# Sorted phases: class membership, counts, ranks and positions ahead of the gates' values, scatters three to nine steps sooner

**Trace summary.** How to read it: one execution, slowest core, us unless ns; L and a number is a source line. 1 busy time by engine, 2 the same in 40 slices (tenths; PEclk the granted TensorE clock), 3 DMA queues, 4 the chain that set the end, 5 groups by cost and what they waited for, 6 DMA issues and landing times.

```text
span 622.5 us, 11145 instructions
## 1 busy us (share of the span) xinstructions
PE 591.6 (95%) x3284; PEld 495.8 (80%) x3284; DVE 477.5 (77%) x1081; ACT 507.7 (82%) x982; POOL 394.8 (63%) x404
## 2 busy tenths in 40 slices
PE   8899999999999999999999999899999999899993
PEld 8678887878878888788878888687888888677882
DVE  6997966699977998689977998559775776566673
ACT  4898788888897889878897889678897889778882
POOL 6656478353884568653884568657785568586254
PEclk9999999999999999999999999899999999999997
DMA  8311025755967689666966889567977789889961
GB/s 229 113 35 35 2 101 141 233 221 208 354 239 248 262 308 365 208 230 254 360 241 212 292 314 364 171 242 261 332 292 233 278 314 375 257 249 324 351 228 38
DMA packets 74009, 148.01 MB, mean 238 GB/s; under 512 B 8743, under 2 KB 42718, under 8 KB 69470
## 3 DMA queue, kind: packets, MB, share of 16 engines
q1 hardware_dynamic: 66116, 135.17, 61.4%
q0 software_dynamic: 7360, 11.87, 6.7%
q10 hardware_dynamic: 474, 0.28, 0.2%
HBM read 37.42 MB, written 13.14 MB: 81 GB/s over the span
## 4 chain that ended last, share of the span: by engine, by line
PE 55%; POOL 16%; DVE 12%; DMA 7%; issue 6%; ACT 1%; POOLq 1%; DVEq 0%; SPq 0%; ACTq 0%
POOL sorted_rows L877 9%; PE z L1576 8%; PE y L1603 8%; PE y L1600 7%; PE y L1601 7%; PE z L1586 7%; PE z L1583 7%; POOL state L857 5%; PE spare L1498 4%; DVE h_lo L1395 4%; DMA rows<-sorted_rows 2%; PE misc L1520 2%; DMA w_job<-w_all 2%; DMA sorted_rows<-rows,position_i 2%; PE misc L1519 2%
## 5 line engine op out<-in xcount | busy, mean ns | idle before, releaser
L1395 DVE TENSOR_TENSOR h_lo<-z,h_hi 128x512 fp32r<-128x512 f32 (+1 forms) x432 | 250.3, 591 | 79.8 <-ACT h_hi L1042 77.7
L1040 ACT ACTIVATE z<-z,w_job 128x512 f32<-128x512 f32 (+1 forms) x368 | 213.2, 579 | 55.0 <-PE z L1586 43.7
L1042 ACT CAST h_hi<-z 128x512 fp32r<-128x512 f32 (+1 forms) x432 | 222.1, 514 | 13.7
L857 POOL TENSOR_TENSOR state<-state,weighted 128x512 f32<-128x512 f32 (+1 forms) x90 | 108.2, 1203 | 78.4 <-DVE weighted L1320 77.2
L1576 PE MATMUL z<-cur_hi,w_job 128*128 128x512 f32 (+2 forms) x368 | 137.2, 373 | 2.1 <-DMA w_job<-w_all 2.0
L1603 PE MATMUL y<-h_lo,w_job 128*128 128x512 f32 (+1 forms) x368 | 130.2, 354 | 5.3 <-DVE h_lo L1395 4.9
L1600 PE MATMUL y<-h_hi,w_job 128*128 128x512 f32 (+1 forms) x368 | 128.8, 350 | 0.0
L1583 PE MATMUL z<-cur_hi,w_job 128*128 128x512 f32 (+2 forms) x368 | 128.8, 350 | 0.0
L1586 PE MATMUL z<-cur_lo,w_job 128*128 128x512 f32 (+2 forms) x368 | 128.7, 350 | 0.0
L1601 PE MATMUL y<-h_hi,w_job 128*128 128x512 f32 (+1 forms) x368 | 128.5, 349 | 0.0
L877 POOL DMA_INDIRECT sorted_rows<-rows,position_i x96 | 101.9, 1061 | 31.8 <-issue 16.6
(11 more groups left out here) (177 smaller groups left out, 786.1 us busy)
## 6 DMA issues: line engine op xcount, KB each, us to landing
w_job<-w_all SPq DMA_DIRECT2D x35, 1026.5 KB, 5.5
w_job<-w_all SPq DMA_DIRECT2D x57, 514.5 KB, 5.4
w_job<-w_all SPq DMA_DIRECT2D x57, 512.0 KB, 5.3
gate_bc<-gate_rows SPq DMA_DIRECT2D x71, 256.0 KB
rows<-sorted_rows SPq DMA_DIRECT2D x24, 266.0 KB, 4.7
gate_bc<-gate_rows SPq DMA_DIRECT2D x37, 128.0 KB
sorted_rows<-rows,position_i POOLq DMA_INDIRECT x96
rows<-wide_rows SPq DMA_DIRECT2D x4, 266.0 KB, 4.4
```

Of the source, the lines that this page charges most:

```text
L857: pool.tensor_tensor(state[job.g][:, cols_at], before, weighted[:, j % TR, 0:job.n], ALU.add).then_inc(added, 1)
L1040: nc.scalar.activation(zs, zs, ACT.Gelu_apprx_tanh, bias=bias).then_inc(gelu_done, 1)
L1042: nc.scalar.copy(h_hi[:, s % ZR, 0:job.n], zs).then_inc(hi_act, 1)
L1395: dve.tensor_tensor(h_lo[:, s % ZR, 0:job.n], zs, hs.bitcast(F32), ALU.subtract).then_inc(lo_done, 1)
```

**Old kernel.**

| what | value |
|---|---|
| median of 3 runs | 625.25 us (620.96 to 628.43) |
| profiled execution, its own time | 624.19 us |
| its span | 622.5 us |
| granted TensorE clock, mean | 0.991 |
| TensorE busy | 591.6 us, 95% |
| VectorE busy | 477.5 us, 77% |
| ScalarE busy | 507.7 us, 82% |
| GpSimd busy | 394.8 us, 63% |
| chain that ended last: PE, POOL, DVE, DMA, issue | 55%, 16%, 12%, 7%, 6% |

**Computes.**

```python
def _more_forward(x, Wg, bg, W1, b1, W2, b2):      # x: (8, 512, 128), layer-normed
    cur = x
    for r in range(4):
        flat = cur.reshape(-1, 128)
        logits = flat @ Wg[r] + bg[r]
        vals, idx = jax.lax.top_k(logits, 2)
        w = jax.nn.softmax(vals, axis=-1)
        cw = jnp.sum(jax.nn.one_hot(idx, 4) * w[..., None], axis=1)
        hmid = gelu(jnp.einsum('nh,ehf->enf', flat, W1) + b1[:, None, :])    # f = 512
        y = jnp.einsum('enf,efh->enh', hmid, W2) + b2[:, None, :]
        cur = cur + jnp.einsum('ne,enh->nh', cw, y).reshape(cur.shape)
    return cur

xn = _layernorm(x)
return x + attention(xn) + _more_forward(xn, ...)
```

**Modification.** Class membership no longer follows the gate values: in the sorted phases it is computed at step 9 instead of 15, as soon as half_sel (which two experts a token has) is there, which the new wait on gate_step ensures. The counts move from step 16 to 10, the rank matmuls from 15 to 10, the positions from 17 and 18 to 12 and 13, the first part of the job table from 22 to 20. The last part of the gates moves from 10 to 11 and its tanh from 13 to 14; the gate values stay at step 15. The scatters move from steps 19 to 42 to steps 16 to 33. In phase 0 all places stay as they were.

```diff
-    "A": 39, "A add": 41, "gates": (7, 8, 8, 10), "tanh": 13, "weights": 15, "count": 16, "ranks": 15,
-    "places": (17, 18), "pairs": (22, 22), "order": 23, "pick": 27, "jobs": 31, "table": 35,
-    "scatter": (19, 20, 20, 20, 21, 23, 24, 24, 25, 27, 31, 33, 35, 35, 40, 42), "ema 2": (2, 3, 4, 5, 6, 9),
+    "A": 39, "A add": 41, "gates": (7, 8, 8, 11), "tanh": 14, "weights": 15, "classes": 9, "count": 10, "ranks": 10,
+    "places": (12, 13), "pairs": (20, 22), "order": 23, "pick": 27, "jobs": 31, "table": 35,
+    "scatter": (16, 17, 18, 18, 19, 20, 21, 22, 24, 25, 26, 28, 29, 30, 32, 33), "ema 2": (2, 3, 4, 5, 6, 9),
...
-    "sorted G copy": 60, "gates": (24, 24, 26, 27), "tanh": 28, "weights": 28, "count": 28, "ranks": 27,
+    "sorted G copy": 60, "gates": (24, 24, 26, 27), "tanh": 28, "weights": 28, "classes": 28, "count": 28, "ranks": 27,
...
-COUNT_AT, RANK_AT, PLACE_AT = sort_steps("count"), sort_steps("ranks"), sort_steps("places")
+CLASSES_AT, COUNT_AT, RANK_AT, PLACE_AT = sort_steps("classes"), sort_steps("count"), sort_steps("ranks"), sort_steps("places")
...
-            def classes(n):
+            def classes(p, n):
+                dve.wait_ge(gate_step, GATE_STEPS * n + 9)
...
                     if gate.weights == s:
                         gate_weights(n)
-                        if n in GROUP_GATES:
-                            classes(n)
+                for p, n in SORT_GATE.items():
+                    if CLASSES_AT[p] == s:
+                        classes(p, n)
```

**Outcome.** Slower: a run takes 1.1% more time than it did.

| | median, us | runs |
|---|---|---|
| before | 622.59 (619.81 to 628.43) | 23 |
| after | 629.97 (626.84 to 634.07) | 23 |

The ratio is 1.0108, with a 95% interval of 1.0086 to 1.0131: the change made the kernel slower by 1.1%. The profiled execution of after has a span of 628.9 us, against 622.5 us before, at a granted clock of 0.993 against 0.991.

The account below looks back on a forecast made before the run. The prediction took TensorE, busy for 95% of the span, to bound the kernel: 625.25 - 5.2 (waits for reloaded rows) + 0.5 (h_lo waits and queued adds) gives about 620.5 us, with a range of 615.5 to 625.5.

Parts of the forecast that it names:

- TensorE bounds the kernel, and only its waits can be won: Over the whole span TensorE is busy for 95%, so only its remaining waits can be won.
- The five waits for the reloaded rows, 5.2 us, go: Before the sorted phases' transposes, TensorE's reload waits, 4.0 us for sorted_rows and 1.2 us for wide_rows, all go.
- The scatters start three steps, about 3 us, sooner: On GpSimd, scattering starts three steps sooner at about 1 us each, more than TensorE's longest reload wait of 2.1 us.
- No work is removed or added, so VectorE's waits move rather than grow; 0.5 us is given back: TensorE's 6.7 us of h_lo waits move, not grow; about 0.5 us lost to them and to adds queued behind scatters.
- The way to a slower kernel: In six sorted phases VectorE lag and held-up adds and weight loads lose 1.3 us each: 628 us; over 1% slower 0.06.

**Why the prediction was wrong.**

The main cause: the change made the kernel 1.1% slower (ratio 1.0108, 1.0086 to 1.0131) because it moved small VectorE operations on SBUF beside long GpSimd tensor operations, for whose end they wait. VectorE's 1081 instructions took 487.0 instead of 477.5 us, and TensorE's waits for h_lo (the low part that VectorE forms in every step) rose from 6.7 to 16.7 us, more than the 5.2 us of waits for reloaded rows that went. With GpSimd's adds and low parts cut to two columns, the changed kernel took 612.73 us and the one before, cut alike, 614.55 us: without the long operations nothing of the loss is left.

- **TensorE bounds the kernel, and only its waits can be won.** Right. The span is 6.4 us longer, and the two large changes in its waits (+10.0 and -5.2 us) give 4.8 us of that.
- **The five waits for the reloaded rows, 5.2 us, go.** Before, TensorE waited for them once in each of five phases; after, not at all, but mostly not for the reason given. Counted from VectorE's first operation on the logits of each phase, the reload started 1.6, 1.0 and 1.0 us sooner in three of the five phases and 0.8 and 0.2 us later in two; only in the first of them was it sooner by more than the wait that went (0.6 us). TensorE came to the transposes 0.7 to 2.0 us later, so that it found the rows there: that these waits went is in the main an effect of the loss. That the time would fall by as much was wrong too. With nothing but denser scatters these waits went as well, and the kernel took 1.0062 (1.0038 to 1.0085) of the time before, because adds queued behind the scatters made TensorE wait 9.5 us instead of 1.6 us. A removed wait is worth what the next one leaves of it.
- **The scatters start three steps, about 3 us, sooner.** Misread and mis-sized. The scatter at 226.05 us, taken for the first, is the second; the first started at 224.74 us. Counted as above (from 208.16 us before and 209.83 us after in the phase looked at), the positions were complete 2.9 us sooner (at 223.27 us), but the first scatter started only 0.5 us sooner (at 225.94 us), the last 2.9 us. In the code the first also needs the gate values, which are still formed at step 15; VectorE completed them at 225.19 us (224.98 + 0.21), 3.4 us later than before, counted alike. In four phases the first scatter starts 0.75 us behind them. The change brought the positions ahead of the values, and the values then set the start.
- **No work is removed or added, so VectorE's waits move rather than grow; 0.5 us is given back.** This is the step that failed: it cost 10.0 us in waits for h_lo. The prediction counted the moved instructions at their old durations. The first operation of the job table, in_a, took 0.16 us before and 1.21 to 1.59 us after in five phases; the cast to position_i 0.17 and, in six, about 0.83 us; the last operation of the gates (gate argument, 0.22 us before) 1.02 us where the timeline shows it. With the table put back from step 20 to 22 the ratio fell from 1.0108 to 1.0051, with the last part of the gates also back from step 11 to 10 to 1.0005 (0.9975 to 1.0036).
- **The way to a slower kernel: VectorE behind in its full stretch, adds held up, about 628 us.** The direction was right, and 1.3 us a phase was near the 10.0 / 6 = 1.7 us by which the waits for h_lo grew. The rise was not: it forecast 2.6 us, and the medians differ by 7.4 us. The chance of 0.06 was far too low, and the reason was missing. Adds and weight loads were not held up in the changed kernel: TensorE waits 1.5 us for adds (1.6 us before) and 2.1 us for weights (2.0 us before).

The forecast stood on a median of three runs, 625.25 us, which lies 2.7 us above that of 23. By luck this made the miss look smaller: 629.97 - 620.5 = 9.5 us in the time, but 12.1 us in the difference (7.4 us slower, where 625.25 - 620.5 = 4.75 us faster was forecast).

How the stretches arise: in one phase GpSimd's low part of the state runs from 218.10 to 219.38 us, and the gates' last operation from 218.44 to 219.46; an add from 221.96 to 223.24, the cast from 222.44 to 223.27; an add from 228.22 to 229.52, in_a from 228.01 to 229.57. The last pair was made by the change twice over: in_a moved from step 22 to 20, and two scatters at steps 16 and 17 pushed the add behind them. With the scatters alone put back to steps 19 to 42 in_a was short again (median 0.155 us), while the row waits returned (2.6 + 1.0 us), and the time stayed at 1.0111 (1.0054 to 1.0167) of before. Other operations met fewer long ones than before the change: over the whole span the first operation of the gates' last part (below_sel from half_sel) fell from 5.5 to 2.0 us, the last product for the positions (beats from beats and member) from 4.6 to 1.7 us, the cast to cur_hi from 31.5 to 28.3 us. The 9.5 us more of VectorE are what is left between the two.

The Trainium skill, "SBUF — State Buffer", section "Who interferes with whom", states this as a rule: a VectorE instruction with two inputs in SBUF contends with a GpSimd instruction that reads SBUF, one in a two-port mode (casts can be) contends as well, one with at most one input there and outside such a mode doesn't, and the second to issue is blocked until the first is done. The trace agrees in which operations are held up: in_a and the gates' operation (two SBUF inputs) are, and h_lo, which reads one input from PSUM, never took longer than 0.69 us in 432 instructions. The cast, with one input, is held up too (0.83 us); which mode it ran in no run here shows. Nor do the recorded starts show who issued first: in_a starts at 228.01 us, before the add at 228.22 us, and yet lasts until that add's end.

What stays open: with the table and the last part of the gates put back, position_i is still stretched (median 0.84 us), TensorE waits 9.1 us for h_lo (6.7 us before) and 3.2 us for the counts (0.5 us before), so the early sort there wins 5.2 us of row waits and spends them again. Whether another placing keeps them was not tried.

**What to carry to other kernels.**

Before small VectorE operations are moved, read what GpSimd has under way where they land: an operation of 0.16 us can take 1.5 us beside a GpSimd tensor operation, and the sum of old durations doesn't show it. Look for it in the median and longest duration of the same instruction before and after, since a stretched instruction counts as busy and not as waiting. And where several engines' lists are keyed to steps, the place on the list isn't the time: two scatters put ahead of an add moved that add onto another engine's work. A wait that is gone from the list isn't yet won: here the rows came hardly sooner, and the engine that had waited for them came later.

**What the runs showed of the hardware that I had not expected.**

A VectorE instruction held up by GpSimd shows as a longer instruction, without idle time before it: in_a 1.55 us for 32x18 elements that take 0.16 us. Cutting GpSimd's tensor operations in the sorted phases to two columns took 19.8 us off VectorE's busy time in the kernel before (477.5 to 457.7 us) and 30.6 us in the changed one (487.0 to 456.4 us), with the same VectorE instructions in each.
